# Query/key projection turned, value product turned, and the stage's orders rearranged in an attention and expert kernel

### What does this kernel compute?

```python
def attn(x, W_qkv, W_o):                      # x: layernormed rows, (16, 165, 256)
    Q, K, V = jnp.split(jnp.einsum('bsi,oi->bso', x, W_qkv), 3, axis=-1)
    Q, K, V = to_heads(Q), to_heads(K), to_heads(V)       # (b, 16 heads, s, 16)
    Q, K = apply_rope(Q), apply_rope(K)
    scores = jnp.einsum('bhqd,bhkd->bhqk', Q, K) / 4.0
    attn = softmax(where(causal, scores, -inf))
    out = jnp.einsum('bhqk,bhkd->bhqd', attn, V)
    return jnp.einsum('bsi,oi->bso', merge_heads(out), W_o)
def moe(x, ...):                              # per row: the two best of 8 experts
    gates = softmax of the two highest logits of x @ router_w
    h = gelu(x @ w1[e] + b1[e]); out = h @ w2[e] + b2[e]
    y = sum over the two experts of gate * (layernorm(x + out) * gamma[e] + beta[e])
h = concat(cls, patches @ W + b, txt)
h = h + attn(layernorm(h)); h = h + moe(layernorm(h))
```

### What was edited?

Queries and keys are projected with the weights as the standing operand, so that they come out turned (features on partitions, 165 rows along); the weight rows are permuted on the host so that rotation partners lie in two halves. The rotated values, split high and low, are spread by twelve DMAs per image into the operand tiles, where 32 f16 transposes on TensorE and four ScalarE evictions stood. The value product keeps f32 weights and values, has values as the standing operand (32 columns for two heads, one half zero) and comes out turned; the softmax sums are a product of the same form with ones; three f16 products per head fall away, and so do the turning of the output and the high/low split of the weights. Scores of the two halves of the partitions are issued alternately. The normalisations move from VectorE to ScalarE with a bias and a scale, and GpSimd makes the bias. Expert weights get a staging buffer for each of the two kinds. The routing and gate chains have fewer steps. All engines have new orders. The diff, cut to its core:

```diff
+                sp.dma_start(stg[:, 0, :].rearrange("p (a f) -> p a f", a=1),
+                             a["w1"].rearrange("e (k p) f -> p (e k) f", p=P)[:, bass.ds(b, 1), :]).then_inc(s["w1st"], 16)
...
+                sp.dma_start(stg[:, 1, :].rearrange("p (a f) -> p a f", a=4),
+                             a["w2"].rearrange("e (k p) f -> p (e k) f", p=P)[:, bass.ds(b * 4, 4), :]).then_inc(s["w2st"], 16)
+            def spread(b, par):
+                turned = 8 * (b - 1)
+                if not isinstance(b, int):
+                    turned = sp.to_reg(turned)
+                sp.wait_ge(s["hi_ok"], b + 1)
+                await_(sp, "st_ps", turned)
+                for q, dst, slots in ((0, QA, (0, 1)), (1, KA, (0, 2))):
+                    for slot in slots:
+                        for two in range(2):
+                            sp.dma_start(dst[2 * slot + two:P:8, par, :, 0:S], qkh[:, two, q, :]).then_inc(s["qk_in"], 16)
+                sp.wait_ge(s["lo_ok"], b + 1)
+                for q, dst, slot in ((0, QA, 2), (1, KA, 1)):
+                    for two in range(2):
+                        sp.dma_start(dst[2 * slot + two:P:8, par, :, 0:S], qkl[:, two, q, :]).then_inc(s["qk_in"], 16)
...
+                    spread(b, par)
+                if there(b - 1):
+                    move_maxima(b - 1, 1 - par)
...
-                    load_w2(b)
-                if there(b - 1):
-                    move_maxima(b - 1, 1 - par)
...
+            def rsqrt(mv, rs, nm, nb, which, b):
+                wait_apart(pool, s["ve" + which + "_ok"], b + 1, s["cleared"])
+                nc.gpsimd.tensor_scalar(rs[:, :, :], mv[:, :, 1:2], LN1_EPS, None, ALU.add).then_inc(s["rsp" + which], 1)
+                nc.gpsimd.tensor_scalar(nm[:, :, :], mv[:, :, 0:1], -1.0, None, ALU.mult)
+                pool.wait_ge(s["rsp" + which], 2 * b + 1)
+                nc.gpsimd.tensor_tensor(rs[:, :, :], rs[:, :, :], mhalf[:, :, :], ALU.pow).then_inc(s["rsp" + which], 1)
+                pool.wait_ge(s["rsp" + which], 2 * b + 2)
+                nc.gpsimd.tensor_tensor(nb[:, :, :], nm[:, :, :], rs[:, :, :], ALU.mult).then_inc(s["rs" + which + "_ok"], 1)
             def rope(b):
-                pool.wait_ge(s["rt_ok"], 3 * b + 3)
-                await_(pool, "hi_ok", 4 * b)
-                nc.gpsimd.tensor_tensor(rt1[:, :, :], rt1[:, :, :], rt2[:, :, :], ALU.add).then_inc(s["rope_ok"], 1)
+                pool.wait_ge(s["rt_ok"], 2 * b + 2)
+                nc.gpsimd.tensor_tensor(rc[:, 0], rc[:, 0], rsn[:, 1], ALU.subtract)
+                nc.gpsimd.tensor_tensor(rc[:, 1], rc[:, 1], rsn[:, 0], ALU.add).then_inc(s["rope_ok"], 1)
...
-                r = rt1[:, :, :].rearrange("p a (q h d) -> p a q h d", q=2, h=NH)
-                for q, slot in ((0, 2), (1, 1)):
-                    nc.gpsimd.tensor_tensor(blk[:, :, q, :, slot * DK:(slot + 1) * DK], r[:, :, q],
-                                            blk[:, :, q, :, 0:DK], ALU.subtract).then_inc(s["lo_ok"], 1)
+                pool.wait_ge(s["hi_ok"], b + 1)
+                await_(pool, "qk_in", 192 * b)
+                nc.gpsimd.tensor_tensor(qkl[:, :, :, :], rc[:, :, :, :], qkh[:, :, :, :], ALU.subtract).then_inc(s["lo_ok"], 1)
...
-                nc.gpsimd.tensor_tensor(e1[:, :, :], ed[:, :, :], consts[:, 0:1].rearrange("p (o a) -> p o a", o=1).to_broadcast([P, 2, 1]),
-                                        ALU.add).then_inc(s["gate_step"], 1)
-                pool.wait_ge(s["gate_step"], 4 * b + 1)
-                nc.gpsimd.tensor_tensor(XR[:, :, 0, D:D + 1], e1[:, :, :],
-                                        consts[:, 1:2].rearrange("p (o a) -> p o a", o=1).to_broadcast([P, 2, 1]),
...
+            def xn_apply(b):
+                act.wait_ge(s["rs1_ok"], b + 1)
+                await_(act, "xT_ps", b)
+                for half in range(2):
+                    ins = nc.scalar.activation(xn[:, half, :], H[:, half, :], ACT.Identity, bias=nb1[:, half, :], scale=rs1[:, half, :])
+                ins.then_inc(s["xn_ok"], 1)
...
             def highs(b):
                 act.wait_ge(s["rope_ok"], b + 1)
-                await_(act, "qa_ps", 4 * b)
-                r = rt1[:, :, :].rearrange("p a (q h d) -> p a q h d", q=2, h=NH)
-                for q, slot in ((0, 0), (1, 0), (0, 1), (1, 2)):
-                    nc.scalar.activation(blk[:, :, q, :, slot * DK:(slot + 1) * DK], r[:, :, q], ACT.Copy).then_inc(s["hi_ok"], 1)
-            def qa_evac(b, par, q):
-                for u in range(2):
-                    act.wait_ge(s["qa_ps"], 4 * b + 2 * q + u + 1)
-                    await_(act, "st_ps", 8 * (b - 1))
-                    src = AQ[:, u, :].bitcast(F16)[:, 0:4 * SR].rearrange("p (j t) -> p j t", j=4)[:, :, 0:S]
-                    nc.scalar.activation((QA, KA)[q][:, par, 4 * u:4 * u + 4, 0:S], src, ACT.Copy).then_inc(s["qa_ev"], 1)
...
             def one(b, par):
-                if there(b - 1):
-                    qa_evac(b - 1, 1 - par, 0)
                 if there(b):
-                    x_high(b)
-                if there(b - 1):
-                    qa_evac(b - 1, 1 - par, 1)
+                    x_high(b, par)
                 if there(b - 3):
                     o_high(b - 3)
+                if there(b - 2):
+                    exps(b - 2, 0)
                 if there(b - 1):
-                    w_high(b - 1, 1)
+                    v_copy(b - 1, 1 - par)
                 if there(b - 2):
-                    exps(b - 2)
+                    exps(b - 2, 1)
+                if there(b):
+                    highs(b)
+                if there(b - 2):
+                    exps(b - 2, 2)
+                if there(b - 3):
+                    x2_apply(b - 3)
+                if there(b - 2):
+                    exps(b - 2, 3)
                 if there(b - 3):
                     x2_turned(b - 3)
                     x2_copy(b - 3)
-                if there(b - 2):
-                    weights_high(b - 2)
-                if there(b):
-                    highs(b)
+                if there(b - 1):
+                    w_high(b - 1, 1)
+                if there(b + 1) and there(b):
+                    xn_apply(b + 1)
                 if there(b - 3):
-                    logits_copy(b - 3)
                     gate_exp(b - 3)
                 if there(b):
                     w_high(b, 0)
-                    v_copy(b, par)
+            xn_apply(0)
             rounds(act, one)
...
+            def o_sums(b):
+                dve.wait_ge(s["sum_ps"], b + 1)
+                await_(dve, "oh_ok", b)
+                await_(dve, "ol_ok", b)
+                nc.vector.reciprocal(oT[:, :, :], both[1]).then_inc(s["rc_ok"], 1)
             def o_norm(b):
                 dve.wait_ge(s["pv_ps"], b + 1)
-                await_(dve, "ot_ps", b)
-                sums = [AT[half][:, 0:NH * (DK + 1)].rearrange("p (h d) -> p h d", h=NH) for half in range(2)]
-                nc.vector.reciprocal(rec[:, 0, :], sums[0][:, :, DK]).then_inc(s["on_ok"], 1)
-                nc.vector.reciprocal(rec[0:TAIL, 1, :], sums[1][0:TAIL, :, DK]).then_inc(s["on_ok"], 1)
-                dve.wait_ge(s["on_ok"], 4 * b + 2)
-                for half, n in ((0, P), (1, TAIL)):
-                    nc.vector.tensor_tensor(On[0:n, half, :].rearrange("p (h d) -> p h d", h=NH), sums[half][0:n, :, 0:DK],
...
             def choose(b, link):
-                wait_apart(dve, s["lgc_ok"], b + 1, s["cleared"])
+                wait_apart(dve, s["lg_ps"], b + 1, s["cleared"])
                 for half in range(2):
...
                 for half in range(2):
-                    ins = nc.vector.max_index(i8[:, half, :], m8[:, half, :], lg[:, half, :])
...
+            def project_qk(b, par):
+                pe.wait_ge(s["xl_ok"], b + 1)
+                await_(pe, "rt_ok", 2 * b)
+                for c in range(4):
+                    w = slice(c * P, c * P + P)
+                    out = AQ[:, c // 2, (c % 2) * S:(c % 2 + 1) * S]
+                    for k in range(KD):
+                        mm(out, wq_h[:, k, w], xh[:, par, k, 0:S], start=(k == 0), stop=False)
+                        mm(out, wq_h[:, k, w], xl[:, par, k, 0:S], start=False, stop=False)
+                        ins = mm(out, wq_l[:, k, w], xh[:, par, k, 0:S], start=False, stop=(k == KD - 1))
                 ins.then_inc(s["qk_ps"], 1)
...
-            def qa_turn(b, q):
-                if q == 0:
-                    pe.wait_ge(s["lo_ok"], 2 * b + 2)
-                else:
-                    pe.wait_ge(s["qa_ev"], 4 * b + 2)
-                for u in (2 * q, 2 * q + 1):
-                    j0 = 4 * (u % 2)
-                    out = AQ[:, u % 2, :].bitcast(F16)
-                    for j in range(4):
-                        for half, n in ((0, P), (1, TAIL)):
-                            src = blk[0:n, half, q, 2 * (j0 + j):2 * (j0 + j) + 2, :].rearrange("p h d -> p (h d)")
```

(129 more changed lines are left out.)

486 lines of the change are left out of this document (190 added, 296 removed).

### Where does the old version spend its time?

One profiled execution on the slowest core, in us unless ns is written; L12 is line 12 of the kernel. 1 busy time (PEld: TensorE's weight loads), 2 busy tenths in 40 slices (PEclk: granted clock), 3 DMA queues, 4 the chain that ended last, 5 costly groups with the idle time before them and its releaser, 6 DMA issues. The chain is left out here.

```text
span 984.1 us, 23780 instructions
## 1 busy us (share of the span) xinstructions
PE 824.4 (84%) x7688; PEld 596.2 (61%) x7689; DVE 583.8 (59%) x1479; ACT 435.9 (44%) x830; POOL 526.2 (53%) x525
## 2 busy tenths in 40 slices
PE   6277898999998999999889885502999999999992
PEld 4134565666566556656646654402999888898772
DVE  1255587677667765876765653321566666666662
ACT  1135345444634554464453443001756545654651
POOL 1134277477656756765663745320166665666763
PEclk9767577667756775776575655555999999999997
DMA  5111111211221121122112101028023332223311
GB/s 175 49 49 58 42 48 55 72 48 39 75 70 35 50 76 41 39 75 71 43 41 64 41 19 28 22 76 242 13 45 55 49 48 43 48 40 40 50 24 22
DMA packets 49515, 54.66 MB, mean 56 GB/s; under 512 B 11585, under 2 KB 44562, under 8 KB 49074
## 3 DMA queue, kind: packets, MB, share of 16 engines
q1 hardware_dynamic: 32242, 35.79, 12.6%
q0 software_dynamic: 14224, 11.95, 7.9%
q10 hardware_dynamic: 2992, 6.17, 2.0%
HBM read 36.19 MB, written 17.54 MB: 55 GB/s over the span
## 5 line engine op out<-in xcount | busy, mean ns | idle before, releaser
L385 POOL DMA_INDIRECT slots<-XR,slotu x64 | 75.8, 1185 | 94.5 <-DVE slotu L695 75.3
L1128 PE MATMUL HP<-xh,W1H 128*128 128x256 f16 (+1 forms) x464 | 119.4, 259 | 1.1 <-issue 0.7
L1129 PE MATMUL HP<-xl,W1H 128*128 128x256 f16 (+1 forms) x464 | 118.4, 257 | 0.0
L1130 PE MATMUL HP<-xh,W1L 128*128 128x256 f16 (+1 forms) x464 | 118.3, 257 | 0.0
L1143 PE MATMUL OP<-W2H,hh 128*128 x392 | 106.8, 273 | 0.2
L1145 PE MATMUL OP<-W2H,hl 128*128 x392 | 106.8, 273 | 0.0
L1144 PE MATMUL OP<-W2L,hh 128*128 x392 | 106.8, 273 | 0.0
L801 PE MATMUL AQ<-ident_h,blk 128*128 128x128 f16 (+1 forms) x512 | 94.4, 248 | 11.5 <-POOL blk L337 10.7
L1187 ACT ACTIVATE hf<-HP,b1s 128x256 f32<-128x256 f32 (+1 forms) x232 | 88.5, 432 | 23.1 <-PE HP L1130 22.5
L1368 POOL TENSOR_TENSOR xb<-X,b2s 128x512 f32<-128x512 f32 (+1 forms) x29 | 30.2, 1042 | 124.4 <-DVE r L1298 97.4
L326 POOL TENSOR_TENSOR rs<-ve,mhalf 128x2 f32<-128x2 f32 x32 | 22.8, 712 | 129.5 <-DVE ve L554 129.4
(11 more groups left out here) (212 smaller groups left out, 2429.1 us busy)
## 6 DMA issues: line engine op xcount, KB each, us to landing
stg<-in_w SPq DMA_DIRECT2D x32, 512.0 KB
X<-slots SPq DMA_DIRECT2D x20, 258.0 KB, 2.7
out<-HR SPq DMA_DIRECT2D x16, 128.0 KB
W2L<-in_patch_t SPq DMA_DIRECT2D x6, 288.0 KB, 8.8
H<-in_txt SPq DMA_DIRECT2D x16, 91.0 KB
HR<-in_txt SPq DMA_DIRECT2D x16, 91.0 KB
slots<-pad SPq DMA_DIRECT2D x5, 258.0 KB, 5.4
X<-slots SPq DMA_DIRECT2D x9, 129.0 KB, 2.0
```

Source lines behind the costliest of these rows:

```text
L385: nc.gpsimd.indirect_dma_start(out=a["slots"], out_offset=bass.IndirectOffsetOnAxis(ap=slotu[0:n, half, c:c + 1], axis=0), in_=XR[0:n, hal ...
L1128: mm(out, wh, xh[:, par, k, 0:n], start=(k == 0), stop=False)
L1129: mm(out, wh, xl[:, par, k, 0:n], start=False, stop=False)
L1130: ins = mm(out, wl, xh[:, par, k, 0:n], start=False, stop=(k == KD - 1))
```

### How long did it take before?

| what | value |
|---|---|
| time, median of 3 runs (lowest to highest) | 985.93 us (984.29 to 986.61) |
| time of the profiled execution | 985.76 us |
| span of the profiled execution | 984.1 us |
| TensorE matmul busy | 824.4 us (84%) |
| VectorE / ScalarE / GpSimd busy | 583.8 / 435.9 / 526.2 us |
| granted TensorE clock, mean | 0.752 of 2.4 GHz |
| DMA traffic | 54.66 MB |

### What was expected?

TensorE was taken to bound the attention round of 34.2 us; 27 us a round, 7 us less in 16 rounds, gave 112 us and the drain a few more: 868 us predicted, between 815 and 925 us.

### Faster or slower?

New time over old: 0.821, so faster.

The changed kernel takes 808.89 us (median of 4 runs, 807.35 to 811.29) where the kernel before takes 985.62 us: a ratio of 0.821, interval 0.8185 to 0.8235.

A forecast was written before the change was run, and what follows sets the result against it.

The forecast's parts named there:

- What was removed: Attention stage, TensorE: transposes 5.6 us, value product 6.4 and 1.4, output turning 1, projection about 2; 16 us a round.
- TensorE then has about 24 us of work: Attention round: TensorE's work left after 16 us is removed and 8 us of f32 products are added.
- 8 us for the new f32 products: TensorE, per round: 64 f32 products overlapping in part, between at most 19 us one after the other and 5 us overlapped.
- full overlap: TensorE, per round: f32 products into the four groups of 32 output partitions overlap and take 5 us.
- the start of the sum: Attention stage before the change: TensorE busy 74.4 of 80 us at a granted clock of 0.65.
- Some waits become visible.: Attention round: twelve transfers stand between the rotation and the next round's scores, so a round takes 27 us.
- lose their splits: Attention round: VectorE and GpSimd lose their high/low splits and stay under 20 us.
- The other side: Slower case: unhidden f32 weight loads and late transfers, round 35 us, about 1000 us; chance 0.07 for slower by over 0.2%.
- The feared 18 us of unhidden f32 weight loads: TensorE, per round: f32 weights load slowly, 0.28 us for 16 columns; 64 loads unhidden would be 18 us.

The follow-up runs named there:

- one that is level with it: Changed kernel with ranks and slots of image b-3 put ahead of values and reciprocal, and maxima and output projection put first on TensorE: 795.1 us, ratio 0.807.
- four moves: Changed kernel with maxima first (811.5 us), output projection first as well (806.1), low part of first expert weights later as well (807.3), or that alone (810.2).

### Why was the prediction wrong?

The prediction had the direction, the stage and the engine right. What went wrong is the sum: it forecast 118 us of gain, by 7 us in each of 16 rounds of 34.2 us, and the measured gain is 177 us, by 10.8 us a round.

**The main cause of the measured gain.** The change takes TensorE's busy time in a round from 31.1 to 17.7 us, and it spreads the score products over the round so that their maxima and exponentials run under other products. By the runs it needs both. With all the new work but the scores of an image in one stretch the kernel took 948.4 us, 0.959 of the time before, where the whole change stands at 0.821. With three cuts of work in the old order (alternate halves, a quarter of the transposes, one value product for three) it took 930.7 us, 0.940: 7.0 us of work went, and 3.3 us of time. What is not shown is the exact share of the order. The one stretch has waits that the old order had not (1.2 us a round for a select on GpSimd, and more for the exponentials), the three cuts are about half of the work that the change saves, and the new order was not tried with the old work. The prediction priced the work and allowed 3 us of waits; it had no term for the order. With the scores in one stretch the time would have lain above its range, so that it missed on this side hangs on a part of the change that it did not weigh.

**What was removed.** The prediction took 16 us a round off TensorE. By the rows it is 5.9 us of transposes, 7.2 us of the old value product, 0.9 us around the output's turning and 1.9 us of the projection: 15.9 us. That step held.

**The step that failed: "TensorE then has about 24 us of work".** The sum took the 16 us from a round of about 31.8 us of work and added 8 us for the new f32 products; 17.7 us were measured, 6.3 us less. Of these, 2.7 us are the f32 products, which take 5.3 us, close to the 5 us that the prediction gave for full overlap. In an order with four products in a row into one group of output partitions they cost 3.2 us a round more and the kernel took 854.5 us, so they are short because neighbours in different groups overlap. Another 2.8 us are the scores with their masks, for which the sum had nothing: both masks are now made first and then the products of both halves together (eight products in 0.40 us, where four took 0.39 us before), and the tail's mask is narrower. It is not the alternate order of the halves, which the kernel can lose at 812.1 us. Masks first and alternate halves, put alone into the kernel before, took 1.1 us of work off a round and yet made it 1.6% slower, because each pair of banks was then waited for together. The last 0.7 us is the start of the sum, read from 80 us where 14 rounds give 31.1 us.

**The clock.** Part of these differences is not fewer columns. The mean granted clock of the rounds rose from 0.68 to 0.78, and the prediction read all durations at the old clock. With the scores in one stretch the same instructions took 20.6 us a round at 0.66, 2.9 us more than in the changed kernel. So by an estimate from these two runs up to 2.9 of the 6.3 us go with the clock; they lie within the terms above. Why the clock rose stays open: before, TensorE was busy 91% of the round at the lower mean, and now it is busy 76%.

**"Some waits become visible."** 3 us a round were allowed, 5.7 us are idle, which takes back 2.7 of the 6.3 us. They are not behind the twelve transfers between rotation and scores that the prediction named: TensorE waits for those 0.8 us in 14 rounds. It waits 1.4 us a round for ScalarE's normalised rows, 1.4 us for the low part of the next rows from VectorE, and 1.4 us for exponentials. But the transfers are close: with each in two the kernel took 919.3 us, since the queue needs 7.7 us to issue twelve and ends 3.7 us before the scores. The second staging buffer is not an extra either: with one buffer 914.0 us, with ScalarE 9.3 us a round at a load.

**VectorE and GpSimd "lose their splits".** True: they fell to 16.5 and 14.8 us a round. For VectorE it is nearly without effect: with 4.3 us a round put back on it the kernel took 817.0 us, 0.5 us a round more. GpSimd matters by its order: the scatters of one image stand in front of the inverse root of the next, a loop of 24.4 us in the round looked at. Making the slots (the places that the scatters write to) before the reciprocal on VectorE brought 796.8 us, 0.808 of the kernel before, the fastest form found apart from one that is level with it (795.1 us).

**The other side.** The feared 18 us of unhidden f32 weight loads did not show: 32 recorded loads took 1.9 us beside products of 2.4 us. What is still open: how much of the 5.7 us goes if the loop on GpSimd is cut at the gates as well (the expert shares of a row, for which the scatter then waited), and how the gain splits between maxima and exponentials, since one run moved both.

### What carries over to other kernels?

Price a rewrite of a software pipeline in two sums, one of the work and one of the waits that the order leaves, and try each alone: here all the new work with the scores in one stretch gave 4%, and the whole change 18%; the new order with the old work was left untried. Before filling an engine's waits, follow the loop that comes back to the same instruction one round later; here four moves that did not shorten that loop gave 3 us at most, and one that did gave 12. A transfer that is hidden should be counted by the queue's issue time too.

### What did the runs show of the hardware that was not expected?

- The same instructions ran at a mean granted clock of 0.78 in rounds of 23.4 us and at 0.66 in rounds of 32.6 us, where TensorE had 12.0 us of idle time in place of 5.7, and took 17 per cent longer. The idle share alone does not order the clocks: the kernel before had 3.1 us of idle time in 34.2 and a clock of 0.68.
- A spread transfer of 128 rows takes 0.64 us to issue on its queue, both with 41 KB (2.52 us for four) and with half of that (5.08 us for eight): halving the bytes did not shorten the issue of one.
- Eight score products of 64 rows take as long a stretch alternately (0.40 us) and one half after the other (0.41 us) when nothing stands between the halves; with a mask between them, each half took 0.39 us.
- On VectorE a reciprocal of 330 f32 columns takes 2.21 us where a multiplication of the same size takes 0.50 us.
